# A four-stage transformer kernel: router of the second attention regrouped, normalization moved into the next chunk, semaphores cleared once, attention pairs written out

**Profiler page.** One profiled execution on the slowest core, in us unless ns is written; L12 is line 12 of the kernel. 1 busy time (PEld: TensorE's weight loads), 2 busy tenths in 40 slices (PEclk: granted clock), 3 DMA queues, 4 the chain that ended last, 5 costly groups with the idle time before them and its releaser, 6 DMA issues. The chain is left out here.

```text
span 3885.5 us, 72882 instructions
## 1 busy us (share of the span) xinstructions
PE 3208.5 (83%) x22900; PEld 1789.6 (46%) x22901; DVE 2548.3 (66%) x6796; ACT 1725.3 (44%) x2040; POOL 1441.4 (37%) x748
## 2 busy tenths in 40 slices
PE   4529999999999899999723588869998995999992
PEld 2302333333333333333213354446666664999992
DVE  6739998989889898998057577734444443333335
ACT  3301887878778787888911122212122111111113
POOL 2311777767777676777800000000000001111110
PEclk8855999999999999999966799977887786999996
DMA  4753333332324333333022000030000002555554
GB/s 108 216 129 72 83 84 83 73 83 68 84 62 86 61 82 81 82 82 66 26 62 54 16 12 11 5 102 12 12 12 12 12 12 73 187 177 184 181 179 157
DMA packets 197676, 309.29 MB, mean 80 GB/s; under 512 B 86224, under 2 KB 142384, under 8 KB 195184
## 3 DMA queue, kind: packets, MB, share of 16 engines
q1 hardware_dynamic: 188576, 282.09, 28.2%
q0 software_dynamic: 7632, 22.16, 1.6%
q10 hardware_dynamic: 1152, 1.05, 0.1%
HBM read 238.91 MB, written 62.13 MB: 77 GB/s over the span
## 5 line engine op out<-in xcount | busy, mean ns | idle before, releaser
L690 DVE CUSTOM_DVE_ANT_0 ps_r<-ps_r,toep 128x512 f32<-128x512 f32 x2048 | 1355.4, 716 | 193.6 <-PE ps_r L623 135.4
L779 ACT ACTIVATE prob<-ps_s,csc 128x1024 f32<-128x1024 f32 x768 | 837.5, 1120 | 186.2 <-PE ps_s L645 133.5
L623 PE MATMUL ps_r<-p 96*128 96x512 bf16 x2048 | 745.9, 403 | 130.4 <-DMA p<-scr_scratch 76.3
L737 POOL TENSOR_TENSOR tb<-tb,toep 128x1024 f32<-128x1024 f32 x256 | 606.4, 2369 | 482.2 <-ACT tb L769 337.9
L645 PE MATMUL ps_s<-p 120*128 120x512 bf16 (+1 forms) x2048 | 617.9, 384 | 42.2 <-ACT tb L769 26.6
L740 POOL TENSOR_TENSOR tb<-tb,mb 128x1024 f32<-128x1024 f32 x256 | 605.9, 2367 | 20.1
L661 PE MATMUL ps_o<-prob,vp 128*32 128x256 f32 x8192 | 552.4, 388 | 1.7 <-ACT prob L779 1.7
L623 PEld LDWEIGHTS ps_r<-p 96*128 96x128 bf16 x2048 | 199.0, 98 | 600.2 <-DVE mp L690 324.2
L769 ACT ACTIVATE tb<-ps_s 128x1024 f32<-128x1024 f32 x256 | 263.1, 1028 | 198.9 <-PE ps_s L645 198.8
L661 PEld LDWEIGHTS ps_o<-prob,vp 128*32 128x32 f32 x8192 | 214.9, 109 | 281.3 <-issue 191.6
L1444 POOL DMA_INDIRECT slots_scratch<-l_xh,l_place x64 | 62.7, 980 | 659.5 <-DVE l_xh L1738 642.4
(11 more groups left out here) (291 smaller groups left out, 3419.5 us busy)
## 6 DMA issues: line engine op xcount, KB each, us to landing
moe_w<-in_W_dram SPq DMA_DIRECT2D x79, 1024.0 KB, 5.3
p<-scr_scratch SPq DMA_DIRECT2D x288, 192.0 KB
mb<-mrow_scratch SPq DMA_DIRECT2D x16, 2048.0 KB, 7.3
scr_scratch<-part SPq DMA_DIRECT2D x64, 384.0 KB, 6.1
p<-scr_scratch SPq DMA_DIRECT2D x96, 128.0 KB
e_xs<-slots_scratch SPq DMA_DIRECT2D x72, 132.0 KB, 2.1
vscr_scratch<-vsb SPq DMA_DIRECT2D x2, 4096.0 KB, 16.5
vp<-vscr_scratch SPq DMA_DIRECT2D x16, 512.0 KB, 22.7
```

What stands on the lines that cost most here:

```text
L623: pe.matmul(ps_r[:, bank, :], buf[:, hh, 0, qt * P:(qt + 1) * P], buf[:, hh, 1, kc * CH:(kc + 1) * CH], start=True, stop=True)\
L690: dve.tensor_tensor_reduce(ps_r[:, bank, :], ps_r[:, bank, :], toep[:, col:col + CH], 1.0, -3.0e38, ALU.mult, ALU.max, mp[:, whose.par, hh ...
L737: pool.tensor_tensor(tb[:, k % DIAGS], tb[:, k % DIAGS], toep[:, col:col + CH].unsqueeze(1) .broadcast_to([P, 2, CH]), ALU.mult).then_inc( ...
L779: act.activation(prob[:, n % RING], ps_s[:, mine % 2], ACT.Exp, scale=csc[:, qb * TB + kb:qb * TB + kb + 1]).then_inc(s["exp"], 1)
```

**Old kernel.**

- median of 3 runs: 3915.65 us (3895.08 to 3932.93)
- profiled execution, its own time: 3887.37 us, span 3885.5 us
- mean granted clock of TensorE: 0.877 of full speed
- busy: PE 3208.5, DVE 2548.3, ACT 1725.3, POOL 1441.4 us
- first attention, first tile product to the last pair: from about 264 us on, about 96 us a pair
- second attention, first memset to the experts' first product: 2548.29 to 3293.26 us
- its chunk 0 (without router), read from 4-us stretches: 2572 to 2636: 64 us
- chunks 1 to 6, from the short stretch at 2640 to that at 3164: 524 us, 87 us each

**Computes.**

```python
# L0_attn: x (2, 2048, 256), 16 heads of 16
scores = einsum('bqhd,bkhd->bhqk', q, k) * scale * exp(-alpha * |i - j|)
out = einsum('bhqk,bkhd->bqhd', softmax(scores), v) @ Wo.T + bo
# L0_ffn: blockwise FP4 linear, silu(gate) * up, FP4 linear
# L1_attn: causal linear attention, 16 heads, 64 features
q_prime, k_prime = relu(q @ proj), relu(k @ proj)
out = (q_prime . cumsum(k_prime v)) / (q_prime . cumsum(k_prime) + 1e-6) @ Wout.T + bout
x = layernorm(x + out)
# L1_ffn: mixture of 8 experts, top 2
logits = x @ router_W + router_b
w, idx = top_k(logits, 2);  w = softmax(w)
y = gelu(layernorm_affine(x) @ W1[e] + b1[e]) @ W2[e] + b2[e] + x
out = sum over the two experts of w * y;  x = layernorm(x + out)
```

**Change tried.** All semaphores are opened and cleared in one block at the start. The pairs of the first attention are written out without a loop, and two strings that order diagonal and other units are new. In the second attention the normalization of chunk c-1 moves from the end of that chunk into the first tile of chunk c, and its last operation from VectorE to ScalarE. The router's transposes move behind tile 1, its logits are interleaved with the output products of tile 2, and the counts, now behind tile 3, take three matrix products on running sums that VectorE makes. The first W1 and the experts' first four tiles are fetched at the end of the second attention, into memory that outlives it. The final stage uses four load semaphores in place of eight.

```diff
-def open_block(nc, ctx, sems, prefix):
-    s = {n: ctx.enter_context(nc.semaphore(prefix + n)) for n in sems.split()}
+def open_sems(nc, ctx):
+    s = {stage: {n: ctx.enter_context(nc.semaphore(stage + n)) for n in names.split()} for stage, names in SEMS.items()}
...
+            for mine in s.values():
+                for n, sem in mine.items():
+                    pool.sem_clear(sem)
...
-SCORE_ORDER = "doodoodoodoooooo"
-EXP_ORDER = "oooodoodooodoodo"
+SCORE_ORDER = "doodooodooodoooo"
+EXP_ORDER = "oooodooodooodood"
...
                 body(eng, None, Pair(0, 0))
-                body(eng, Pair(0, 0), Pair(0, 1))
-                with eng.Fori(0, PAIRS // 2 - 2) as it:
-                    for c in (1, 2):
-                        body(eng, Pair(it, c), Pair(it, c + 1))
-                body(eng, Pair(0, PAIRS - 3), Pair(0, PAIRS - 2))
-                body(eng, Pair(0, PAIRS - 2), Pair(0, PAIRS - 1))
+                for c in range(PAIRS - 1):
+                    body(eng, Pair(0, c), Pair(0, c + 1))
                 body(eng, Pair(0, PAIRS - 1), None)
...
                 sp.wait_ge(s["table"], up_to(2))
-                for par in range(2):
...
+                fetch_w1(0)
+                sp.wait_ge(s["put"], SCATTERS * NCH)
+                for i in range(XS):
+                    row = sp.value_load(g["row"][0:1, i:i + 1], min_val=0, max_val=E * REGION - P)
+                    sp.dma_start(xs[i], g["slots"][bass.ds(row, P), :]).then_inc(es[f"fetched{i}"], 16)
+                fetch_w1(1)
...
-                    for t in range(TPC + 1):
-                        for far in range(t):
-                            mm = pe.matmul(out[:, t * E:(t + 1) * E], ones[:], mk[:, far, :], start=(far == 0),
-                                           stop=(t == TPC and far == t - 1), skip_group_check=True)
-                        if t < TPC:
-                            pe.matmul(out[:, t * E:(t + 1) * E], tri[:], mk[:, t, :], start=(t == 0), stop=True,
-                                      skip_group_check=True)
+                    pe.matmul(out[:, 0:TPC * E], tri[:], mk[:].rearrange("p t e -> p (t e)"), start=True, stop=False,
+                              skip_group_check=True)
+                    pe.matmul(out[:, 0:TPC * E], ones[:], cum[:, 0:TPC].rearrange("p t e -> p (t e)"), start=False, stop=True,
+                              skip_group_check=True)
+                    pe.matmul(out[:, TPC * E:(TPC + 1) * E], ones[:], cum[:, TPC], start=True, stop=True,
+                              skip_group_check=True).then_inc(s["full"], 1)
...
                                 outputs(t, 2 * two + odd)
+                                if c and t == 2:
+                                    router_logits(c - 1, 2 * two + odd)
...
-                        if c and t == 2:
+                        if c and t == 1:
+                            router_turn(c - 1)
+                        if c and t == 3:
                             router_count(c - 1)
...
+                def norm(r):
+
+                    act.wait_ge(s["stat"], up_to(r * (2 * TPC) + 2 * TPC))
+                    act.activation(rstd[:].unsqueeze(2), mv[:, :, 1:2], ACT.Sqrt, bias=eps[:, 0:1]).then_inc(s["root"], 1)
+                    act.wait_ge(s["neg"], up_to(r + 1))
+                    for t in range(TPC):
+                        act.activation(x1[:, r * TPC + t, :], z[:, t, :], ACT.Identity, bias=neg[:, t:t + 1],
+                                       scale=rstd[:, t:t + 1]).then_inc(s["norm"], 1)
...
+                        if c and t == 0:
+                            norm(c - 1)
...
-                    dve.tensor_tensor(mk[:], oh[:, 0], oh[:, 1], ALU.add).then_inc(s["picked"], 1)
+                    step(dve.tensor_tensor(mk[:], oh[:, 0], oh[:, 1], ALU.add))
+                    dve.tensor_copy(cum[:, 1], mk[:, 0]).then_inc(s["step"], 1)
+                    count[0] += 1
+                    step(dve.tensor_tensor(cum[:, 2:TPC + 1], mk[:, 1:TPC], mk[:, 0:TPC - 1], ALU.add))
+                    dve.tensor_tensor(cum[:, 3:TPC + 1], cum[:, 3:TPC + 1], cum[:, 1:TPC - 1], ALU.add).then_inc(s["picked"], 1)
...
+                        if c and t == 0:
+                            norm_stats(c - 1)
...
-                    normalize(dve, s, c, z, x1[:, tiles_of(c)], st, mv, rstd[:])
```

More of the change, by code:

```diff
@@ L41 @@
 FROM_ZERO = ("xload0", "xload1", "load0", "load1", "put", "put0", "put1")
-def open_block(nc, ctx, sems, prefix):
-    s = {n: ctx.enter_context(nc.semaphore(prefix + n)) for n in sems.split()}
+SEMS = {
+    "t_": "loaded dist expd ident cdist cexp csplit ctr cev wstored prep",
+    "p_": "wload xload0 xload1 qk_ps v_ps vout qk_ev v_ev scaled hi split0 split1 out0 out1 vset",
+    "a_": "setup waug p1load0 p1load1 p2load0 p2load1 vload0 vload1 mload0 mload1 mbc ring_full ring_free "
+          "mred msplit mstore score copied decayed less exp value evac rec stored0 stored1",
+    "fw_": "load q tr ev",
+    "o_": "w load0 load1 tr trev y z stat root inv norm q qtr qtrev eps",
+    "f_": "xload0 xload1 x1 up silu h q tr trev down z stat root inv norm eps",
+    "l_": "set2 w rw full readA readV score mask out ot state den inv2 ao zb stat root inv neg norm hstat "
+          "hroot hinv hneg hnorm step picked ready put table bounds zeroed wfill2 rows tail",
+    "c_": "eps diff exp gates base first stat root inv neg norm out0 out1 got0 got1 got2 got3",
+    "e_": "fetched0 fetched1 fetched2 fetched3 wfill0 wfill1 turned affine up biased act down y named put0 "
+          "put1 bfill",
+    "all_": "passed",
+}
+def open_sems(nc, ctx):
+    s = {stage: {n: ctx.enter_context(nc.semaphore(stage + n)) for n in names.split()} for stage, names in SEMS.items()}
     with nc.Block() as block:
@@ L1290, in pick_first, with first_tokens @@
     step(dve.tensor_tensor(out, out, t.unsqueeze(2).broadcast_to([P, TPC, E]), ALU.is_equal))
+def first_tokens(w):
+    return [w["pt"][:, 2 + i // 2, (1 + i % 2) * ROW:(2 + i % 2) * ROW] for i in range(XS)]
 def stage_linear_router(nc, g, a, w):
     with ExitStack() as ctx:
-        s = open_block(nc, ctx, "setup set2 w rw full readA readV score mask out ot state den inv2 ao zb "
-                       "stat root inv norm eps hstat hroot hinv hneg hnorm step picked ready put table "
-                       "bounds zeroed wfill2 rows tail passed", "l_")
+        s = g["sems"]["l_"]
         sb = lambda n, sh, dt=F32: ctx.enter_context(nc.sbuf_tensor("l_" + n, sh, dt))
@@ L1366, in _ @@
             def _(pool):
-                pool.memset(bd[:], 0.0).then_inc(s["setup"], 1)
+                for n in ("biased", "act", "down"):
+                    pool.sem_inc(g["sems"]["e_"][n], 1)
+                pool.memset(bd[:], 0.0).then_inc(s["set2"], 1)
+                pool.wait_ge(s["set2"], up_to(1))
                 pool.memset(eps[:], EPS).then_inc(s["set2"], 1)
@@ L1483, in router_turn, with router_logits @@
                         mm.then_inc(s["full"], 1)
[L1485 to L1493, removed]
+                def router_logits(r, t):
+                    if t == 0:
+                        open_item((r, "logit", 0), (r, "rT", 0), (r, "rT", 1))
+                    out = ps_r[:, slot[r, "logit", 0] % RB, :]
+                    for kc in range(KC):
+                        mm = pe.matmul(out[:, t * E:(t + 1) * E], xT[:, kc, t * P:(t + 1) * P], rw[:, kc, :],
+                                       start=(kc == 0), stop=(kc == KC - 1))
+                    if t == TPC - 1:
+                        mm.then_inc(s["full"], 1)
                 def router_count(r):
@@ L1775, in _ @@
                             masks(k)
-                        if t == 0:
+                        if c and t == 0:
+                            norm_stats(c - 1)
+                        if c and t == 1:
+                            router_stats(c - 1)
+                        if t == 2:
                             dve.wait_ge(s["norm"], up_to(c * TPC))
@@ L1803, in _ @@
                                .then_inc(s["ao"] if r == 0 else s["readV"], 1)
-                        if c and t == 2:
+                        if c and t == 0:
+                            norm_scale(c - 1)
+                        if c and t == 1:
+                            router_scale(c - 1)
+                        if c and t == 3:
                             router_place(c - 1)
@@ L1960, in up @@
                     pe.wait_ge(s["affine"], up_to(tile.times(READS, READS)))
-                    if not tile.early(2):
-                        pe.wait_ge(s[f"wfill{tile.par}"], up_to(tile.half(16)))
+                    pe.wait_ge(s[f"wfill{tile.par}"], up_to(tile.half(16, 16)))
                     pe.wait_ge(s["biased"], up_to(tile.times(1, UP0 - 1)))
```

140 lines of the change are left out of this document (70 added, 70 removed).

**Estimate beforehand.** Loop breaks were to cost the first attention time, and TensorE to pace the second. Savings of 45+85+12+8 = 150 us, discounted a little, gave 3775 us, range 3705 to 3850.

**After the run.** New time over old: 0.9398, so faster.

The changed kernel takes 3674.05 us (median of 4 runs, 3667.28 to 3697.07) against 3913.02 us for the kernel before beside it (4 runs): a ratio of 0.9398, interval 0.9337 to 0.946. Its profiled execution took 3675.41 us, span 3673.5, mean clock 0.912.

What follows compares the result with a forecast made beforehand.

Steps and rivals of the forecast that it cites:

- the two deciding stages: First attention, losing about 9 us at each of five loop breaks, and second attention, where TensorE sets the pace.
- half of the remaining excess to go: 12 us a chunk, 85 us in seven: Second attention: short counts, spread logits and free VectorE remove half the later chunks' remaining excess over chunk 0.
- 5 us a chunk saved by work alone: Second attention: counts fall from 28 to 6 instructions, logits stay; the work alone saves 5 us a chunk.
- the new order of diagonal units I count as nothing: First attention: reordering units saves nothing, since TensorE is almost never idle between the breaks.
- the jumps of the first attention's loop back to its start, 9 us each, 45 in all: First attention: five breaks, taken for code refetch behind backward jumps, vanish when pairs are written out; 45 us saved.
- The rival, that code written out is fetched late at every pair end: First attention: late fetch at all 15 pair ends, 9 us each, +90 us, ending at 3965 us; slower given 0.04.
- before the experts 12 us: Entry to the experts: early fetching and fewer counts save 12 us of TensorE's 28.36 us wait.
- 8 us from clearing semaphores once: Whole kernel: clearing once moves work rather than removing it, but saves 8 us of barriers.

**Why the prediction was wrong.**

The direction, the two deciding stages and the mechanism named for each were right: jumps back in the first attention, and in the second the clock behind narrow products and at the start of a chunk. The sum was 150 us, told as 140; the profiled executions differ by 212 and the medians by 239. The main cause of the outcome is TensorE's clock in the second attention: the time that it spends at 1.2 GHz there fell from 285 to 48 us, and the stage lost 140 us. Sixteen score products take 2.08 us at 1.2 GHz and 1.16 at 2.4, which makes those 237 us worth an estimated 105. Two executions of the changed kernel with the same instructions differ by 119 us of such time and by 41.4 us in the stage, which makes them worth 82. Next come the first attention with 70 us, and work and waits in the second that went.

- **Step that failed: "half of the remaining excess to go: 12 us a chunk, 85 us in seven".** This is the term for the second attention, and it was too small. The excess of a later chunk, which carries the router, over chunk 0, which does not, was 87 - 64 = 23 us. The later chunks now take about 70 us, so 17 of the 23 went. The stage fell from 745.0 to 604.9 us; without the entry to the experts that is 132 us, 19 a chunk where 12 was forecast. The half stood on no row: chunk 0 showed what a chunk costs at full clock, and no row told how much of the way there the change would go. The sum was also off in its own terms: with 5 us a chunk saved by work alone, 18 remain, and half of those with the 5 is 14 a chunk, 98 in seven; the 12 is half of the whole 23. In the first profiled execution three quarters of the excess went; in another, profiled later, the stage took 646.3 us with 167 us at 1.2 GHz, so the size varies, though the median of ten executions lies near the first.
- **What lowered the clock, shown in runs.** Two kinds of place did it. The first is narrow products in a row: with the old counts put back into the changed kernel (28 instructions of 8 columns a chunk instead of 6) it took 3752.4 us, 78 more, of which only 23 are in the counts themselves. Eleven extra products a chunk of 8 columns made the clock fall a second time in each chunk, to 0.56 right behind them, and the stage took 669.7 us; eleven of 128 columns, as long and with TensorE as busy, made no such fall, and it took 620.7 (one execution each). The router's 16 logit instructions of 8 columns, put in one piece, made the clock fall behind them in five of seven chunks.

  The second is a short wait. At the chunk's start: with the normalization back at the chunk's end TensorE waited 6.7 us in seven chunks, and the kernel took 3709.65 us, 36 more. Three unread VectorE reductions there made a wait of 6.4 us and cost 38 us; one made none and cost nothing. The fall at that place comes without the wait too, and in some executions it is as long; with the wait all six executions were slow.

  The two kinds hang together: the new counts alone in the kernel before gave 45 us, with 317 us still at 1.2 GHz in the second attention. The clock fell there at the normalization and also behind the new counts, for whose running sums TensorE waited 1.7 us a chunk; in the changed kernel, where they stand a tile later, that wait is 0.1 us in six chunks, and the clock stays up. So the counts' new place did part of what the prediction gave to their fewer instructions.

  The Trainium skill says of this clock, page "TensorE: Matmul & The Clock Gate", part 1: "the default state is throttled, and activity releases the throttle." The trace agrees as far as the waits go: with three reductions, which made the wait of 6.4 us, six executions had mean clocks of 0.899 to 0.903 and took 3711.21 to 3720.13 us; with one reduction and no wait six had 0.905 to 0.915 and took 3667.66 to 3694.51 us.
- **Step that failed: "the new order of diagonal units I count as nothing".** With the old order put back, the first attention took 18.0 us longer. The reason given, that TensorE is almost never idle between the breaks, could not show it: TensorE is busy 197 of 200 us in either order. What changed is VectorE's row maxima (busy 189 of 200 us in the new order, 187 in the old): they waited 46.2 us for TensorE's products in the old order, 24.0 in the new, between 500 and 1700 us. That this wait is the whole of the 18.0 us is likely by its size and not shown.
- **Right, a little small: the jumps of the first attention's loop back to its start, 9 us each, 45 in all.** With the loop of two pairs put back the first attention was 54.4 us longer, with one of four pairs 21.7: five jumps and two, 10.9 us each. The rival, that code written out is fetched late at every pair end, fell: VectorE's idle time with nothing but issue to wait for went from 32.6 to 1.1 us, and TensorE's 33.0 us of it in front of the row-maximum products went (500 to 1700 us). That the jumps fetch code again is supported by the packets of an instruction queue, 172 before and 150 after. The Trainium skill says of the fetch of code, page "Runtime: NRT & Kernel Launch", section "Instruction fetch mechanics": "Branching breaks sequential prefetch. A taken branch whose target isn't in the current 2-page window forces a DMA fetch of the target page before execution can continue". The trace agrees: the loop's body held over 3,000 TensorE instructions (768 large products and as many weight loads a pair, two pairs), while the experts' loop, with 400 in its body, has no wait of TensorE at its jumps. The two differ in more than length: at the first attention's jumps the DMA engines were full.
- **Too large: before the experts 12 us.** TensorE's wait fell from 28.36 to 20.50 us, and by undoing the early fetch 6.6 of that is the fetch.
- **Not borne out: 8 us from clearing semaphores once.** All clears now stand ahead of GpSimd's first table, which starts at 17.97 instead of 2.44 us; the first row-maximum tile comes 9.4 us later, and what the later stages gain (8.9 us between the attentions, 2.2 behind) only makes that up. But the stretch between the attentions varies, from 581.5 to 597.2 us in fourteen profiles with the new clears, against 606.1 and 596.0 in two with the old, so a gain of the size forecast is not excluded either.
- **Not foreseen: the measurement's own clock.** The profiled execution that the forecast was read from took 3887.37 us at a mean clock of 0.877, the top of what that kernel shows (0.862 to 0.877 over 35 executions), 26 us under the median of 3913.02. That is why the medians differ by 239 where the profiles differ by 212.

What stays open: what sets how soon the clock comes back after a fall. Two executions of the changed kernel with the same instructions spent 604.9 and 646.3 us in the second attention, 48 and 167 us of it at 1.2 GHz. The counts were not measured in the kernel before with only their place changed, so the shares of place and of instructions are not known apart. And of the interleaving of the logits alone only a likely size is known: with the four tiles' logits in one piece the median was 23 us higher, in a spread of 51 us of the changed kernel's ten executions.

**What to carry to other kernels.**

Price a short TensorE piece, or a wait of under a microsecond, by the clock behind it and not by its own duration: widen narrow products or put them between large ones, and move another engine's work away from the place where TensorE would wait for it. A loop whose body is thousands of instructions long can pay at every jump back, here 10.9 us; write it out, or put more into one iteration. Before one reads a difference of a per cent from two profiles, see where each execution lies among the executions of its kernel, and what clock it had.

**What the runs showed of the hardware.**

- Behind 22 instructions of 8 columns, 2.60 us in a row at a busy TensorE, the clock fell to 0.56; behind 22 of 128 columns, 2.70 us, it stayed at 1.00.
- A wait of TensorE of about 0.9 us a chunk (6.4 us in seven) cost 38 us of the median, about six times its length.
- A jump back to the start of a loop with over 3,000 TensorE instructions in its body cost 10.9 us (54.4 us for five, 21.7 for two), at full DMA engines; written out, the same code ran on without it.
- The clock's return differs between executions of the same code, 8 us in one and 21 in the other at one place, and with it the time: 3665.82 us at a mean clock of 0.915, 3717.17 us at 0.897.
- Clearing all semaphores on GpSimd delayed its first table by 15.5 us; spread over five engines, by 3.8.
